# Query-side scores in half-size pieces, the router's front inside attention, and earlier requests for expert weights

## The chip, the cores and the metric

The kernel runs as one program on all 8 cores of a Trainium2 chip. Each core works on its own batch element of 2048 tokens; the cores exchange nothing. The metric is device time in microseconds (us) of the slowest core. Times of the kernel before: 2088.44, 2093.86 and 2096.79 us, median 2093.86 us.

## The reference

Two blocks follow one another, each `x = x + layernorm(f(layernorm(x)))`, for x of 8 x 2048 x 1024 in float32.

```
# attention: 16 heads of 64, chunks of W = 512 queries that see their own
# chunk causally and the whole chunk before it
scores = einsum(qc, kcat) / 8          # kcat = previous chunk, own chunk
out    = softmax(where(mask, scores, -inf)) @ vcat;   out @ w_out

# feed-forward: RMS norm, then a mixture of 8 experts, the best 2 per token
t      = x * rsqrt(mean(x*x) + eps) * norm_scale
logits = t @ gate_w + gate_b           # 1024 -> 8
w      = softmax(top_k(logits, 2))
h      = swiglu(t @ w1 + b1)           # 1024 -> 2 x 2048, clipped
y      = sum over experts of w * (h @ w2 + b2)
return x + y
```

## The kernel before

There are two blocks of instructions with a barrier between them: attention and the mixture of experts.

**Attention.** It is written as one list, `ORDER`, made by `schedule()`. Each item has a due time in steps; the list is sorted by it, and each engine walks the list and issues its own items in that order. A step g = 0 to 31 stands for one pair of heads in one chunk of 512 queries (8 pairs in each of 4 chunks; p = g mod 8). In step g the list holds:

- items `q`: the query-side scores of pair g, which serve only to find the row maximum. There are 8, one for each head and 128 queries, due 0.08 step apart. For each, TensorE writes up to 1024 keys into the one two-bank PSUM tile `psS` (L559, L560, mask L562), VectorE reduces it to a maximum (L379), and TensorE waits for that reduction before the next `q`. Then `shift` (L387, L389), `shiftT` (L568) and `shiftcopy` (L395, and two small DMAs at L267) put the negated maximum as two more rows under the queries.
- items `k` and `av` of pair g-2: key-side scores (L581, mask L584), the exponential on ScalarE (L474), and attention times values (L600). `rec` and `ao` normalize.
- projections for later steps: `qp`, `kp` (L511, bank `psP[0]`) and `v` (L523, bank `psP[1]`).
- in steps p = 3 to 6 of chunks 1 to 3, the output projection `o` of one 128-token tile of the chunk before (L540, bank `psP[1]`). `oevict` (L465) copies it to the one buffer `tmpa`; then `ostat`, `orstd`, `oadd` form the layernorm and the residual sum in `xre` (two tiles), and `x1s` (L280) stores it to DRAM as x1. For the last chunk the four tiles come after the last step.

Beside all this, GpSimd's queue converts the expert weights from float32 to bf16, DRAM to DRAM, with 16 large DMAs issued in the first 150 us (L316, L318). Loads of x (L259, L274), the small copies and the stores of x1 go through SyncE's queue.

**Between the parts** (the start of `sp_moe`, `pool_moe`, `dve_moe` and so on). x1 is read back (four DMAs of 2 MB); statistics of 16 tiles (L1010 to L1014); `qb` = (x - mean) * norm_scale (L1033); TensorE transposes it in float32 (L844), ScalarE and VectorE copy it out of PSUM, and TensorE multiplies by `gate_w` (L879). ScalarE writes the scaled tokens `t2r` (L952) and the normalized residual `xnr` (L959), which SyncE stores. GpSimd's queue meanwhile loads the first expert's `wupc`, `wupa`, and, once all gate products are done, `wdn`, `b1bc`, `b2bc`. A chain of small VectorE operations from L1043 on turns the logits into lists of tokens for 39 blocks of 128 rows (ready at `idx_ok`), after which `tokens(0)` gathers the first block.

**The experts.** Block b: four units of up-projection (L911), SwiGLU, and down-projection (L932). Units 0 and 1 read `wupa`, units 2 and 3 `wupc`. Weights come through indirect DMAs whose rows are out of range, and so skipped, when the expert doesn't change. `wupc` has a second half into which `stage(t, j)` fetches the next expert's 2 x 2 MB (from float32); `dve_home` (L1269) copies a half home at the end of every block. `cv = nb * (2 + j) - 4k` (nb blocks of this expert, k the block within it) asks for stage j when it lies in 0 to 3: at one half and three quarters of the expert's blocks.

## Time and profile before

| | |
|---|---|
| median of 3 runs | 2093.86 us |
| the profiled execution | 2088.01 us, span of its slowest core 2086.0 us |
| spans of the 8 cores | 2048.5 to 2086.0 us |
| busy in the span | TensorE 76%, VectorE 57%, ScalarE 35%, GpSimd 28% |
| attention, to the last `ao` | ends near 812 us |
| last gate product to first up-projection | 1002.7 to 1040.6 us |
| blocks of the experts | 1040.6 to about 1991 us |

The time of the profiled execution lies 2.0 us over its span: what is outside the first and the last instruction. A mean granted TensorE clock of 1.00 is 2.4 GHz, 0.50 is 1.2 GHz. Busy shares of a stretch say how much room an engine has there; the waits say who holds up whom.

### The profile page before, as it was taken

To read this page: it belongs to the slowest core of one execution; us is meant where nothing else is said; L and a number is where in the kernel's file an instruction comes from. 1 tells how busy PE (TensorE), PEld (TensorE's weight loads), DVE (VectorE), ACT (ScalarE), POOL (GpSimd) and SP (SyncE) were. 2 spreads that over 40 slices of the span, in tenths; PEclk is the share of its full clock that TensorE was granted. 3 is DMA by queue.
4 is the path that set the end of the run, shared out by engine and by line. 5 is a ranking of instruction groups with operands and counts; after the bars stand their busy time and mean duration, and the time that the engine had idled before them with its cause. 6 is when DMAs were issued, how large, how long until landed. Compare 5 with 4: busy or idle time off the path is not lost.

```text
span 2086.0 us, 28099 instructions; the slowest of 8 cores (2048.5 to 2086.0 us)
## 1 busy us (share of the span) xinstructions
PE 1583.7 (76%) x8168; PEld 746.8 (36%) x8168; DVE 1199.1 (57%) x1721; ACT 721.7 (35%) x1295; POOL 575.6 (28%) x481
## 2 busy tenths in 40 slices
PE   0667788888878876039478799997999969989930
PEld 0223233333323322039334344443444434444410
DVE  6355566546655652243554467565667656656747
ACT  0144355555555545025122133232232222323323
POOL 3000000000000000000133456564556644655525
PEclk9999999999999978555588899998999989999975
DMA  9999999999999901854469846959245987692295
GB/s 168 124 131 114 113 143 144 124 125 138 144 117 124 127 31 53 208 204 166 167 175 279 231 123 116 278 95 305 41 72 82 293 192 192 135 264 32 46 290 204
DMA packets 100496, 318.53 MB, mean 153 GB/s; under 512 B 40768, under 2 KB 46912, under 8 KB 92416
## 3 DMA queue, kind: packets, MB, share of 16 engines
q0 software_dynamic: 78352, 244.73, 64.0%
q1 hardware_dynamic: 22000, 72.01, 10.6%
q8 instruction: 75, 1.23, 0.3%
q14 instruction: 69, 0.57, 0.1%
HBM read 960.27 MB, written 116.92 MB: 516 GB/s over the span
## 4 chain that ended last, share of the span: by engine, by line
PE 53%; DMA 14%; DVE 13%; issue 7%; DVEq 6%; POOL 3%; ACT 2%; another core or an unknown queue 1%; ACTq 1%; POOLq 0%; SPq 0%
PE psU L911 18%; PE psY L932 9%; DMA wupa<-wub,dni 8%; DVE mxv L379 6%; PE psP L511 4%; PE psS L559 3%; PE psV L879 2%; PE psT L581 2%; DMA wdn<-wdb,dni 2%; PE psO L600 2%; PE psS L560 2%; PE psS L562 2%; DVEq L1252 2%; PE psP L540 2%; DMA xres<-x 2%
## 5 line engine op out<-in xcount | busy, mean ns | idle before, releaser
L911 PE MATMUL psU<-wupa,xfm 128*128 128x512 bf16 x1248 | 299.9, 396 | 74.6 <-DMA wupa<-wub,dni 73.2
L379 DVE TENSOR_REDUCE mxv<-psS 128x1 f32<-128x768 f32 (+7 forms) x256 | 228.2, 891 | 192.5 <-PE psS L562 191.2
L474 ACT ACTIVATE attnT<-psT 128x512 bf16<-128x512 f32 x448 | 222.0, 507 | 299.7 <-PE psT L584 131.7
L969 ACT ACTIVATE gt<-gt 128x512 f32<-128x512 f32 x156 | 98.3, 630 | 607.6 <-DVE gt L1225 607.5
L932 PE MATMUL psY<-wdn,hf 128*128 128x512 bf16 x1248 | 295.3, 380 | 6.4 <-DMA wdn<-wdb,dni 4.4
L911 PE MATMUL psU<-wupc,xfm 128*128 128x512 bf16 x1248 | 282.1, 379 | 0.0
L1225 DVE TENSOR_TENSOR gt<-psU,b1bc 128x512 f32<-128x512 f32 x156 | 107.7, 691 | 287.2 <-PE psU L911 285.0
L511 PE MATMUL psP<-t1fm,wqk 128*128 128x512 bf16 x512 | 182.8, 397 | 26.8 <-DVE kaug L373 22.4
L1269 DVE COPY wupc<-wupc 128x8192 bf16 x76 | 174.6, 2297 | 47.3 <-issue 26.6
L911 PEld LDWEIGHTS psU<-wupa,xfm 128*128 128x128 bf16 x1248 | 122.6, 101 | 219.4 <-issue 100.6
L778 POOL DMA_DIRECT2D wupc<-wuc x2 | 1.5, 769 | 701.0 <-DMA x<-xre 701.0
L932 PEld LDWEIGHTS psY<-wdn,hf 128*128 128x128 bf16 x1248 | 121.5, 98 | 154.7 <-issue 8.8
L758 POOL DMA_INDIRECT wdn<-wdb,dni x76 | 145.5, 1914 | 92.6 <-PE psY L932 73.1
L581 PE MATMUL psT<-qaug,kaug 128*128 128x512 bf16 x448 | 156.4, 350 | 17.4 <-ACT attnT L474 16.3
L911 PEld LDWEIGHTS psU<-wupc,xfm 128*128 128x128 bf16 x1248 | 118.6, 98 | 129.0
L600 PE MATMUL psO<-attnT,vbuf 128*128 128x512 bf16 x448 | 157.0, 351 | 0.2 <-ACT attnT L474 0.2
L769 POOL DMA_INDIRECT zt<-ysb,sidx x39 | 93.5, 2398 | 222.5 <-ACT ysb L998 202.7
L559 PE MATMUL psS<-kaug,qaug 64*128 64x512 bf16 x192 | 77.4, 403 | 72.9 <-DVE mxv L379 67.2
L975 ACT COPY hf<-psV 128x512 bf16<-128x512 bf16 x156 | 91.1, 584 | 80.0 <-PE psV L921 79.8
L1233 DVE SCALAR_TENSOR_TENSOR ht<-gt,lt 128x512 bf16<-128x512 f32 x156 | 108.4, 695 | 13.7 <-PE psV L921 1.5
L1226 DVE SCALAR_TENSOR_TENSOR lt<-psU,b1bc 128x512 f32<-128x512 f32 x156 | 106.1, 680 | 0.0
L844 PE MATMUL psU<-idf,qb 128*128 128x128 f32 x128 | 30.9, 425 | 93.1 <-DVE qb L1033 93.1
(232 smaller groups left out, 2176.3 us busy)
## 6 DMA issues: line engine op xcount, KB each, us to landing
wub<-wua POOLq DMA_DIRECT2D x8, 4096.0 KB, 378.7
wdb<-wdn POOLq DMA_DIRECT2D x8, 4096.0 KB, 414.5
xln<-x SPq DMA_DIRECT2D x16, 512.0 KB, 15.2
xre<-x SPq DMA_DIRECT2D x16, 512.0 KB, 13.5
x<-xre SPq DMA_DIRECT2D x16, 512.0 KB, 13.5
xres<-x SPq DMA_DIRECT2D x4, 2048.0 KB, 44.3
zt<-xnr SPq DMA_DIRECT2D x16, 512.0 KB, 2.7
x1b<-x SPq DMA_DIRECT2D x16, 512.0 KB, 12.6
```

Source lines behind the costliest of these rows:

```text
L379: e.tensor_reduce(mxv[:, 8 * (g % 2) + n:8 * (g % 2) + n + 1], psS[:, klo:512 + 128 * (n % 4 + 1)], AX.X, OP.max).then_inc(mx_ok, 1)
L474: e.activation(attnT[:, (u % NA) * W + qs:(u % NA + 1) * W], psT[u % 2][:, qs:512], AF.Exp).then_inc(p_ok, 1)
L511: mm = e.matmul(psP[0][:, :], wqk[:, m:m + 128], t1fm[c % 2][:, kc * W:(kc + 1) * W], start=(kc == 0), stop=(kc == KC - 1))
L559: e.matmul(psS[:, 0:512], q, kaug[0:64, h0:h0 + W], start=True, stop=True)
L581: mm = e.matmul(psT[u % 2][:, qs:512], kaug[:, h0:h0 + 128], qaug[:, q0 + qs:q0 + W], start=True, stop=(kq < 4))
L600: e.matmul(psO[hh][:, qs:512], vb[:, v0:v0 + 128], attnT[:, (u % NA) * W + qs:(u % NA + 1) * W], start=(n % nk == 0), stop=(n % nk == nk - ...
L758: e.indirect_dma_start(out=dst, out_offset=None, in_=table[:, :], in_offset=bass.IndirectOffsetOnAxis(ap=idx, axis=0), bounds_check=most, ...
L911: mm = e.matmul(psU[n % 2][:, g * 512:(g + 1) * 512], xfm[b % 2][:, kc * B:(kc + 1) * B], w[:, w0 + kc * 1024 + g * 512:w0 + kc * 1024 + ( ...
L932: mm = e.matmul(psY[:, t * 512:(t + 1) * 512], hf[m % 2][:, c * B:(c + 1) * B], wdn[u // 2][:, u % 2 * DW + c * D + t * 512:u % 2 * DW + c ...
L1225: e.tensor_tensor(g[:, :], ps[:, 0:512], b1bc[b % 2][:, u * 1024:u * 1024 + 512], OP.add).then_inc(g_ok, 1)
L1233: e.scalar_tensor_tensor(ht[n % 2][:, :], g[:, :], CSAT, l[:, :], OP.min, OP.mult).then_inc(h_ok, 1)
L1269: e.tensor_copy(wupc[:, j * UW:(j + 1) * UW], wupc[:, ds(src, UW)]).then_inc(cp_ok, 1)
```

## The change

1. **Scores in pieces.** `q` writes at most 512 keys: 16 pieces for a step of chunks 1 to 3 (previous and own keys apart), 8 in chunk 0. `psS` is used as two halves in turn, counted through all `q` and `shiftT` items (`TURN`), and an item waits only for the one two before it (`FREE`). The pieces are spread over 0.92 of a step; `shift`, `shiftT` and `shiftcopy` come 0.3 to 0.4 step later. One more small VectorE operation joins the two maxima.
2. **Router front inside attention.** For each tile, after `oadd`, in the list: statistics (`xstat`), two Ln/Exp pairs (`xrstd`, `xsinv`), `xn` into the buffer the projection came from (`otmp`: `tmpa`, or for the last chunk a quarter of `xln`), its store `xns`, `xq`, `t2`, its store `t2s`, and in two halves the transposes `qT`, one copy `qTe`, the gate products, and `ge`, through `psP[1]`. The stretch between the parts goes away, with its reload of x1. `oevict` of the next tile now waits for the store of `tmpa`. Both halves of `o` come last in their step, one after the other. `xr` moves 0.35 step later.
3. **First loads.** They are issued after the last stores, in the order `wupa`, `b1bc`, `b2bc`, `wdn`, `wupc`.
4. **Stages** are asked for at one quarter and one half.

```diff
-            for i in range(8):
-                add(g + 0.02 + 0.08 * i, "q", g, i)
-            add(g + 0.68, "shift", g)
-            add(g + 0.74, "shiftT", g)
-            add(g + 0.76, "shiftcopy", g)
+            dt, nt = 0.92 / pieces(g), 0.92 / pieces(min(g + 1, C * KC - 1))
+            for i in range(pieces(g)):
+                add(g + 0.03 + dt * i, "q", g, i)
+            add(g + 1.0, "shift", g)
+            add(g + 1.03 + 1.5 * nt, "shiftT", g)
+            add(g + 1.03 + 2.5 * nt, "shiftcopy", g)
...
-        if outs:
-            kinds.append(("o", c - 1, p - 3, 0))
...
         if outs:
-            kinds.append(("o", c - 1, p - 3, 1))
+            kinds += [("o", c - 1, p - 3, 0), ("o", c - 1, p - 3, 1)]
...
-        w = (0.95 - t0) / max(len(kinds), 1)
+        w = (0.85 - t0) / max(len(kinds), 1)
...
-    add(t - 0.3, "xr", c, j)
+    add(t + 0.05, "xr", c, j)
     add(t + 1.02, "ostat", c, j)
     add(t + 1.1, "orstd", c, j)
     add(t + 1.2, "oadd", c, j)
-    add(t + 1.6, "x1s", c, j)
+    add(t + 1.25, "x1s", c, j)
+    add(t + 1.26, "xstat", c, j)
+    add(t + 1.32, "xrstd", c, j)
+    add(t + 1.40, "xscale", c, j)
+    add(t + 1.46, "xsinv", c, j)
+    add(t + 1.48, "xn", c, j)
+    add(t + 1.5, "xns", c, j)
+    late = 0.42 if c < C - 1 else 0.0
+    add(t + 1.54 + late, "xq", c, j)
+    add(t + 1.56 + late, "t2", c, j)
+    add(t + 1.58 + late, "t2s", c, j)
...
+def gating(add, t, w, c, j, h):
+    add(t + 0.3 * w, "qT", c, j, h)
+    add(t + 0.45 * w, "qTe", c, j, h)
+    add(t + 0.98 * w, "gate", c, j, h)
+    add(t + 1.05 * w, "ge", c, j, h)
...
+    def otmp(c, j):
+        return tmpa[:, :] if c < C - 1 else xln[:, j * D:(j + 1) * D]
...
-                if h == 0 and tt >= 1:
-                    e.wait_ge(x1_ok, tt)
-                e.copy(tmpa[:, h * 512:(h + 1) * 512], out_bank(c, j, h)).then_inc(oe_ok, 1)
+                if h == 0 and 1 <= tt and c < C - 1:
+                    e.wait_ge(xn_st, 16 * tt)
+                e.copy(otmp(c, j)[:, h * 512:(h + 1) * 512], out_bank(c, j, h)).then_inc(oe_ok, 1)
...
+        e.wait_ge(xn_st, 16 * NT)
+        e.wait_ge(t2_st, 16 * NT)
+        e.wait_ge(wbf_st[0], 32)
+        for u in range(NP):
+            e.dma_start(out=wupa[u][:, :], in_=wub_d[u * 128:(u + 1) * 128, :]).then_inc(up_in[u], 16)
+        e.dma_start(out=b1bc[0][:, :], in_=b1_d[0:1, :].broadcast_to([128, U * 1024])).then_inc(b1_in[0], 16)
+        e.dma_start(out=b2bc[:, :], in_=b2_d[0:1, :].broadcast_to([128, D])).then_inc(b2_in, 16)
+        for j in range(NP):
+            e.dma_start(out=wdn[j][:, :], in_=wdb_d[j * 128:(j + 1) * 128, :]).then_inc(dn_in[j], 16)
         for j in range(NP):
             e.dma_start(out=wupc[:, j * UW:(j + 1) * UW], in_=wuc_d[j * 128:(j + 1) * 128, :],
                         max_dma_last_dim=8192).then_inc(up_in[NP + j], 16)
...
-            e.scalar_tensor_tensor(cv[:, :, j], s["nb"], float(2 + j), s["kk"], OP.mult, OP.add)
+            e.scalar_tensor_tensor(cv[:, :, j], s["nb"], float(1 + j), s["kk"], OP.mult, OP.add)
```

## Rows read from the trace of the kernel before

**Rows 1.** The span in 40 equal slices: share of the DMA engines.
```profile
DMA  9999999999999901854469846959245987692295
```

**Rows 2.** Busy time by stretch: PE, PEld, DVE, ACT, POOL, clock, DMA, GB/s.
```profile
88.00:232.00 144.00, 101.36 (x540) 40.77 (x538) 73.10 (x143) 55.33 (x122) 0.75 (x1) 0.96 1.01 119
...
468.00:594.00 126.00, 106.66 (x540) 42.19 (x539) 82.79 (x123) 67.11 (x144) 0.00 (x0) 0.93 1.01 138
...
925.00:1005.00 80.00, 77.60 (x372) 77.50 (x370) 28.79 (x36) 42.20 (x46) 1.62 (x4) 0.50 0.39 155
```

**Rows 3.** Waits of TensorE in attention, 63 to 812 us: total, times, longest.
```profile
PE psS L559 <- DVE mxv L379: 67.2, 111, 2.5
PE psP L511 <- DVE kaug L373: 22.4, 13, 1.9
...
PE psS L568 <- DVE hl L389: 13.1, 10, 1.7
PE psS L560 <- DVE mxv L379: 12.8, 22, 1.3
```

**Rows 4.** Groups of instructions by form, attention: the reduction at two widths.
```profile
L379 DVE TENSOR_REDUCE mxv<-psS 128x1 f32<-128x1024 f32 x48 | 58.8, 1225 | 25.4 <-PE psS L562 25.0
...
L379 DVE TENSOR_REDUCE mxv<-psS 128x1 f32<-128x512 f32 x16 | 11.1, 692 | 10.8 <-PE psS L562 10.7
```

**Rows 5.** Timeline of VectorE: last chunk's tiles, first logit operation, last index.
```profile
819.47 0.69 DVE L409 BATCH_NORM_STATS2 ost<-tmpa 128x6 f32<-128x512 f32 x1 [7.32 <-ACT tmpa L465]
...
821.94 0.81 DVE L420 TENSOR_SCALAR tmpa<-tmpa,ost 128x1024 f32<-128x1024 f32 x1 [0.67 <-ACT ost L438]
...
825.37 0.69 DVE L409 BATCH_NORM_STATS2 ost<-tmpa 128x6 f32<-128x512 f32 x1 [1.31 <-ACT tmpa L465]
...
1002.71 0.29 DVE L1043 TENSOR_TENSOR lg<-psV,ss 128x128 f32<-128x128 f32 x1 [5.87 <-PE psV L879]
...
1033.17 0.18 DVE L1178 CAST sidx<-tokf 128x39 int32<-128x39 f32 x1
```

**Rows 6.** The chain that ended last: one router tile, and the first up-projection.
```profile
929.00 1.80 PE psU L844 x8
930.80 3.21 PE psV L879 x16
...
1040.63 6.48 PE psU L911 x16
```

**Rows 7.** Groups by form, 845 to 1005 us: the router's large operations.
```profile
L1033 DVE SCALAR_TENSOR_TENSOR qb<-xres,xmv,nsb 128x1024 f32<-128x1024 f32 x16 | 20.3, 1277 | 0.4 <-ACT t2r L952 0.4
L959 ACT ACTIVATE xnr<-xres,xmr,xrr 128x1024 f32<-128x1024 f32 x16 | 19.9, 1242 | 0.0
L952 ACT ACTIVATE t2r<-qb,ss 128x1024 bf16<-128x1024 f32 x16 | 18.2, 1137 | 1.6 <-DVE qb L1033 1.6
...
L956 ACT COPY qT<-psU 128x512 f32<-128x512 f32 x16 | 9.3, 584 | 31.6 <-PE psU L844 31.6
```

**Rows 8.** Line 280, stores of x1: issue to landing over all 16.
```profile
DMA to landing us min/median/max: 2.7/13.5/19.5
```

**Rows 9.** DMA issues of 251 to 253 us, two back to back: us to landing.
```profile
xln<-x SPq DMA_DIRECT2D x1, 512.0 KB, 14.1
xre<-x SPq DMA_DIRECT2D x1, 512.0 KB, 20.5
```

**Rows 10.** Timeline of SyncE: first and last of four successive stores of x1.
```profile
502.25 0.33 SPq L280 DMA_DIRECT2D x<-xre  x1
...
581.08 0.33 SPq L280 DMA_DIRECT2D x<-xre  x1
```

**Rows 11.** Busy time by stretch: bf16 loads alone, and stage DMAs (columns as above).
```profile
1018.00:1023.00 5.00, 0.00 (x0) 0.00 (x0) 4.92 (x5) 0.00 (x0) 0.00 (x0) 0.50 0.99 328
1071.00:1080.00 9.00, 9.00 (x56) 4.54 (x54) 5.95 (x10) 3.35 (x6) 3.60 (x4) 1.00 1.03 218
```

**Rows 12.** Timeline: a stage request, and TensorE at two changes of expert.
```profile
1067.74 1.17 POOL L758 DMA_INDIRECT wupc<-wuc,sti  x1 [0.30 <-DVE lt L1226]
...
1103.13 5.94 PE L911 MATMUL psU<-wupa,xfm 128*128 128x512 bf16 x16 [18.47 <-DMA wupa<-wub,dni]
...
1327.29 6.50 PE L911 MATMUL psU<-wupa,xfm 128*128 128x512 bf16 x16 [4.51 <-DMA wupa<-wub,dni]
```

**Rows 13.** Waits, 1040 to 2020 us: total, times, longest.
```profile
PE psU L911 <- DMA wupa<-wub,dni: 73.2, 11, 18.5
```

More of the change, by code:

```diff
@@ L42, with pieces, piece @@
     KCUM.append(KCUM[-1] + units(_g))
+def pieces(g):
+    return 16 if g >= KC else 8
+PCUM = [0]
+for _g in range(C * KC):
+    PCUM.append(PCUM[-1] + pieces(_g))
+def piece(g, n):
+    return (n // 2, n % 2) if g >= KC else (n, 1)
 def key_tile(g, n):
@@ L100, in schedule @@
                     add(t + 0.24, "ao", g - 2, 2 * n // nu)
+        od, op = (g - 2) // KC, (g - 2) % KC
+        gated = g > 1 and od > 0 and 3 <= op < 7
+        if gated and g + 1 >= C * KC:
+            for h in range(2):
+                gating(add, g + 0.1 + 0.4 * h, 0.3, od - 1, op - 3, h)
         if last:
@@ L142, in residual, with score_banks @@
     add(t + 1.2, "oadd", c, j)
-    add(t + 1.6, "x1s", c, j)
-ORDER = schedule()
+    add(t + 1.25, "x1s", c, j)
[9 more added lines that the diff above has]
+    add(t + 1.58 + late, "t2s", c, j)
+    if c == C - 1:
+        for h in range(2):
+            gating(add, t + 1.6 + 0.2 * h, 0.2, c, j, h)
+def gating(add, t, w, c, j, h):
[3 more added lines that the diff above has]
+    add(t + 1.05 * w, "ge", c, j, h)
+ORDER = schedule()
+def score_banks():
+    turn, free = {}, {}
+    k, done = 0, {}
+    for what, *a in ORDER:
+        if what == "q":
+            key, done[k] = (a[0], a[1]), ("max", PCUM[a[0]] + a[1] + 1)
+        elif what == "shiftT":
+            key, done[k] = (a[0], "T"), ("copy", a[0] + 1)
+        else:
+            continue
+        turn[key] = k % 2
+        if k >= 2:
+            free[key] = done[k - 2]
+        k += 1
+    return turn, free
+TURN, FREE = score_banks()
 def build_nc():
@@ L281, in sp_attn @@
                             in_=xre[:, (j % 2) * D:(j % 2 + 1) * D]).then_inc(x1_st[j % 2], 16)
+            elif what == "xns":
+                c, j = a
+                tt = 4 * c + j
+                e.wait_ge(xn_ok, tt + 1)
+                e.dma_start(out=zt_d[tt * 128:(tt + 1) * 128, :], in_=otmp(c, j)).then_inc(xn_st, 16)
+            elif what == "t2s":
+                c, j = a
+                tt = 4 * c + j
+                e.wait_ge(t2_ok, tt + 1)
+                e.dma_start(out=t2_d[tt * 128:(tt + 1) * 128, :], in_=t2r[:, :]).then_inc(t2_st, 16)
     def pool_attn(e):
@@ L537, in pe_attn @@
                         e.wait_ge(oe_ok, 2 * (tt - 2) + h + 1)
-                    last[1] = (oe_ok, 2 * tt + h + 1)
+                    if c < C - 1:
+                        last[1] = (oe_ok, 2 * tt + h + 1)
                 s0 = (KC * c + dk) % NO * W
@@ L544, in pe_attn @@
                     mm.then_inc(o_mm, 1)
+            elif what == "qT":
+                c, j, h = a
+                tt = 4 * c + j
+                e.wait_ge(*last[1])
+                e.wait_ge(q_ok, tt + 1)
+                for kc in range(4):
+                    tr = e.transpose(psP[1][:, kc * 128:(kc + 1) * 128], qb[:, h * 512 + kc * 128:h * 512 + (kc + 1) * 128], idf[:, :])
+                tr.then_inc(qT_mm, 1)
+                last[1] = (qTe_ok, 2 * tt + h + 1)
+            elif what == "gate":
+                c, j, h = a
+                tt = 4 * c + j
+                e.wait_ge(qTe_ok, 2 * tt + h + 1)
+                if tt == 0 and h == 0:
+                    e.wait_ge(par_in, 32)
+                for kc in range(4):
+                    mm = e.matmul(psP[1][:, 0:E], qT[:, kc * 128:(kc + 1) * 128], gwt[:, (4 * h + kc) * E:(4 * h + kc + 1) * E],
+                                  start=(kc == 0), stop=(kc == 3))
+                mm.then_inc(g_mm, 1)
+                last[1] = (ge_ok, 2 * tt + h + 1)
             elif what == "q":
@@ L779, in pool_moe @@
                         max_dma_last_dim=8192).then_inc(up_in[NP + j], 16)
-        e.wait_ge(wbf_st[0], 32)
-        for u in range(NP):
-            e.dma_start(out=wupa[u][:, :], in_=wub_d[u * 128:(u + 1) * 128, :]).then_inc(up_in[u], 16)
-        e.wait_ge(g_mm, NT)
-        for i in range(2):
-            e.wait_ge(t2_st[i], 8 * NT)
-            e.wait_ge(xn_st[i], 8 * NT)
-        for j in range(NP):
-            e.dma_start(out=wdn[j][:, :], in_=wdb_d[j * 128:(j + 1) * 128, :]).then_inc(dn_in[j], 16)
-        e.wait_ge(xn_ok, NT)
-        e.dma_start(out=b1bc[0][:, :], in_=b1_d[0:1, :].broadcast_to([128, U * 1024])).then_inc(b1_in[0], 16)
-        e.dma_start(out=b2bc[:, :], in_=b2_d[0:1, :].broadcast_to([128, D])).then_inc(b2_in, 16)
         e.wait_ge(idx_ok, 1)
```

256 lines of the change are left out of this document (130 added, 126 removed).

## The prediction

> **What bounds the kernel now.** I read the views in this order.
>
> The strip of 40 slices, 52 us each, first [rows 1]. The DMA engines are full for the first 14 slices, to about 730 us: the float32-to-bf16 conversion of the expert weights. That matters for everything this change adds to attention's DMA traffic.
>
> Then busy time by stretch. In chunk 0 (88 to 232 us) TensorE is busy 101 of 144 us, VectorE 73 [rows 2]. In 468 to 594 us, which holds the four steps with an output projection, they are busy 107 and 83 of 126 us. So TensorE bounds attention loosely, with VectorE at 66% beside it. From 925 to 1005 us TensorE is full, but at a granted clock of 0.50 (1.2 GHz), on float32 transposes and gate products: a stage of its own.
>
> Then the waits. TensorE waits for the score reduction 67.2 + 12.8 us and for the shift 13.1 us, together 93.1 us; for the copy of the keys another 22.4 us [rows 3]. The timeline and the chain give the borders: the last `ao` ends at 812.15 us (819.47 less 7.32), logits start at 1002.71, the index is ready at 1033.4, and the first up-projection starts at 1040.63 [rows 5, 6]. So 190.6 us lie between attention's last pair and the logits. In the experts' 950 us TensorE waits 73.2 us for `wupa` [rows 13]; the rest is a steady pace that the change doesn't touch.
>
> **Part 1, scores in pieces.** What it can remove is the 93.1 us of waits, plus part of the 22.4, since `kp` now ends 0.15 step ahead of the next `qp` instead of 0.05. What it adds: a reduction costs 0.159 us plus 1.04 ns a column, from (1225 - 692)/512 [rows 4], so splitting adds 0.16 us x 192 = 31 us of VectorE over 24 steps, 1.3 us each. In chunk 0, with VectorE half idle, and in the steps without a projection I expect most of it back; in the steps with projections VectorE fills up, see part 2, and little comes back. I take 61 us of relief in all, a little over half of 93.1 + 22.4. `shiftcopy` moves from 0.76 to about 1.17, which leaves its DMAs 0.85 step, 22 us, before `k` reads them, against 13.5 us for a much larger store [rows 8]: cost nothing, and what would be late without that cover is TensorE at the first `k` of a step. Bounds: nothing, if VectorE takes over as the bound; 108 us, if every such wait goes.
>
> **Part 2, the router's work inside attention, 12 tiles.** TensorE: a tile's transposes take 1.80 us and its gate products 3.21 us at 1.2 GHz [rows 6], 5.0 in all, so 2.5 us at 2.4 GHz, which attention has most of the time [rows 2]: 30 us for 12 tiles, of which waits that exist cover some. The two halves of `o` now follow each other on one bank, so the second waits for a ScalarE copy of 0.58 us [rows 7] plus the way there, about 1 us x 12. Two gate halves hand `psP[1]` on through VectorE, another fraction of a microsecond each. I take 32 us net; bounds 0, all of it inside waits that exist, and 55. ScalarE gets 1.24 + 1.14 + 2 x 0.58 us [rows 7] and four one-column operations, about 4.4 us on the 14 it is busy in a step: covered. SyncE's queue gets two stores a tile; `xr`, issued 0.35 step later, keeps 1.15 step, 30 us, ahead of `oadd`. VectorE per tile: two statistics and their small companions 1.8 us (819.47 to 821.94, less 0.67 [rows 5]), `xq` 1.28, small ones 1.0: 4.2 us. On a step that VectorE fills for 0.66 x 26.3 = 17.3 us this and the 1.3 of part 1 make 22.8 of 26.3, so in-order waits will keep such a step near its present length. That is why I give those 12 steps no relief.
>
> **The new wait, the one that matters most.** `oevict` of the next tile waits on ScalarE until the store of `tmpa` has landed. In the list `xn` stands at t + 1.48, the store at t + 1.50, the next tile's `oevict` at t + 1.68 to 1.71: 0.2 step apart. Four stores of x1 lie 78.8 us apart in three steps [rows 10], so a step is 26.3 us and the cover about 5 us. A store of 512 KB lands in 13.5 us in the median, 2.7 when the conversion is over, 19.5 at worst [rows 8]. Of two back to back the second lands 6.4 us after the first [rows 9], and here `x1s` is issued 0.25 step earlier, and loads of x ahead of that. Behind the waiting ScalarE instruction are the exponentials `k`; TensorE has two banks of them and then stops, and VectorE after it. So it is on the path. It falls between tiles 0-1, 1-2, 2-3 of three chunks: 9 times. Low bound 13.5 - 5 = 8.5 us each while DMA is full; high 17 us, with 21.5 to land. I take 13 us for the six in chunks 1 and 2, as two or three transfers are in flight (nearer rows 9's second). In chunk 3 the conversion ends, though 9 MB of new stores push that end beyond 730 us; a store of 2.7 us doesn't show, and I take 2 us for the three. Together 6 x 13 + 2 = 80 us, bounds 50 and 150.
>
> The Trainium skill ("DMA: Bandwidth & Descriptors", "Queues, rings and completion order") says that each DMA engine takes the queue rows with work in turn, a packet at a time. With equal turns a store would get half of the 139 GB/s that the stretch moves [rows 2], 512 KB in 7.5 us, and land after 2.7 + 7.5 = 10 us; less the cover of 5 that is 5 us a tile for six tiles, and a sum of 1986 us. The 13.5 us of [rows 8] say that the turns are less than equal, and I go by them.
>
> **Part 3, the end of attention.** Today a tile of the last chunk takes 5.9 us (819.47 to 825.37) [rows 5], 1.3 of it waiting for an eviction that four buffers now take off: 4.6. Added, in series in one tile, since `ge` of one tile stands ahead of `ostat` of the next in VectorE's order: the second statistics and rstd 2.5 (819.47 to 821.94); the second factor, a round trip of 0.67 and four small operations, 1.3; `xq` 1.3; transposes and gate 5.0 [rows 6] at the low clock that this sparse stretch will have; two copies by ScalarE 1.2 [rows 7]; two `ge` 0.4. Sum 16.3 us, x 4 = 65. Logits then start at 819.5 + 65 = 884.7 instead of 1002.7 on today's clock: 118 us less. Bounds: 20 us a tile makes it 103; 12.5 us (full clock, some overlap) 133.
>
> **Part 3b, first loads.** They start with the last store, 2 us ahead of the logits. `wupa`, `wdn` (2.1 MB x 4), `b1bc` (2.1), `b2bc` (0.5) are 11.0 MB at 328 GB/s, 34 us; `wupc`, 4.2 MB from float32 at 218 GB/s, 19 us [rows 11]. So they end 51 us after the logits' start. Before, the index took 30.7 us and the first up-projection came 37.9 us after the logits. The gather of the first tokens goes into the same queue at 31 us, behind `wupc`, and lands at 51 + 4; with the transposes the first up-projection comes at 57. Cost 19 us, bounds 0 (the gather gets past) and 30.
>
> The same page ("Queues, rings and completion order") has descriptors of one ring taken in order, by which the gather stands behind all loads. The sum without that rule would be 19 us lower, a rival below.
>
> **Part 4, stages.** The wait at a change of expert is 18.5 us where both stages are asked for in the last block (request 1067.74, wait to 1103.13) and 4.5 us where none is [rows 12]. Counting 22 us a block between TensorE's waits (1103.13 to 1327.29 is 3 + 6 blocks and a wait), the experts have 2, 3, 6, 4, 9, 3, 5 and 7 blocks, and the large waits stand behind those of 2, 3, 4 and 3. With requests at one quarter and one half, those of 3 and 4 blocks lose theirs (about 10, 10, 6 us) and that of 2 half (8 us). Against it, an expert of 3 blocks asks in its first block, ahead of its own second `wdn`: about 10 us, twice. Net -12 us; bounds -35 (no such collision) and +10.
>
> **Sum.** Against the profiled execution's 2088.0 us: -61 + 32 + 80 - 118 + 19 - 12 = -60, so 2028 us. That execution lies 5.9 us under the median, so 2034 us is the prediction.
>
> **Rivals.**
> - *The store wait is covered.* ScalarE reaches `oevict` late anyway, or the store lands in 7 us: 15 us instead of 80. For it: ScalarE is busy for only 67 of 126 us and TensorE's other waits shift work. Against: one list orders both ends. 2034 - 65 = 1969 us.
> - *The gather gets past the loads.* 2034 - 19 = 2015 us.
> - *The pieces bring nothing*: VectorE, fuller by 31 + 50 us, is the bound and the relief of 61 us is missing: 2095 us, no change. For it 22.8 of 26.3 us; against it chunk 0, where VectorE is half idle.
> - *Slower.* One mechanism: SyncE's queue backs up. In the step with two loads, both stores and `t2s`, 2.3 MB at 512 KB in 6.4 us take 29 us, more than the step, and `xns` lands after four transfers, 13.5 + 3 x 6.4 = 33 us: 28 us exposed, x 9 = 252 instead of 80, 2206 us. It decides from (2104 - 1954)/9 = 16.7 us a tile. Against: only one or two steps of a chunk hold all five.
>
> **How the numbers follow.** Forecast 0.42, its own range 1995 to 2070. Store covered 0.26. Gather past 0.12. Pieces bring nothing 0.10. Slower 0.08. The remaining 0.02 is any larger gain. The range reaches from 1940, the first rival with 30 us more of relief, to 2100, just over the third. A measurement of this kernel tells 0.5% (10 us) from no change. Faster takes the forecast, two rivals, four tenths of the third, and the rest: 0.86; same 0.06; slower 0.08.
>
> **What would show it.** In attention, `psS` waits down to some 30 us; nine waits of ScalarE in the `tmpa` copy on the store, 8 to 17 us each; steps with projections at 26 us or more beside those. Four tiles of 16 us at the end; gather landing just after `wupc`. Experts of 3 and 4 blocks followed by waits near 5 us, and a new one for `wdn` or `dve_home` in first blocks. Wrong it would be if the store wait is not there, or if chunk 0 keeps its length.

## The result: 2% slower, and the profile after

The changed kernel takes 2143.34 us in the median of 10 runs (2136.67 to 2194.69) against 2102.84 us (10 runs) for the kernel before beside it. The ratio is 1.0212, 95% interval 1.0166 to 1.0258. Some executions of either kernel run at a lower granted clock on the cores of one die and are some per cent longer; the medians include them, this ratio and all ratios below leave them out. I had forecast 2034 us, faster, with a range that ends at 2100. The profiled execution after took 2139.16 us, with a span of 2137.4 us.

Four borders, taken on every core of the profiled execution and given as the median of the eight cores (the profile's printed core, 0, is up to 13 us later in attention than this median):

| us | before | after | difference | forecast |
|---|---|---|---|---|
| last `ao` starts | 814.0 | 950.3 | +136 | +51 |
| from there to the first logit | 189.0 | 86.2 | -103 | -118 |
| to the first up-projection | 37.8 | 64.5 | +27 | +19 |
| from there to the end | 1036.8 | 1017.4 | -19 | -12 |

The last three behave about as forecast. The first one holds 85 of the 101 us by which the sum is off: +136 where -61 + 32 + 80 = +51 had been summed.

Busy time by stretch in the kernel after (PE, PEld, DVE, ACT, POOL, granted clock, DMA share, GB/s), against [rows 2]. The second and fourth row are stretches with output projections in chunks 1 and 2, the third and fifth stretches without.

```profile
88.00:232.00 144.00, 117.93 (x548) 44.73 (x549) 73.08 (x155) 57.34 (x125) 0.75 (x1) 0.83 1.01 121
306.00:420.00 114.00, 75.41 (x337) 30.86 (x336) 57.48 (x122) 44.38 (x97) 0.00 (x0) 0.79 1.01 138
447.00:560.00 113.00, 104.39 (x525) 41.84 (x524) 72.94 (x148) 68.58 (x138) 0.00 (x0) 0.99 1.00 136
560.00:700.00 140.00, 87.11 (x383) 34.90 (x382) 67.76 (x142) 51.40 (x111) 0.00 (x0) 0.75 1.01 135
700.00:814.00 114.00, 106.69 (x523) 41.80 (x523) 69.97 (x141) 68.10 (x135) 0.00 (x0) 0.98 0.35 56
```

Read the counts as well as the times: 383 products in 140 us of the fourth row are 2.7 a microsecond, against 4.3 in [rows 2]. TensorE is busy 62% of that row, and at a granted clock of 0.75. VectorE is busy 48%, so it is not the bound that I had feared.

Waits in attention of the kernel after, TensorE's four largest and then ScalarE's one on a store (total, times, longest), against [rows 3]:

```profile
PE psP L715 <- ACT tmpa L607: 85.4, 12, 17.7
PE psS L766 <- DVE mxv L472: 29.1, 13, 3.1
PE psP L685 <- DVE kaug L465: 18.1, 12, 2.5
PE psS L759 <- DVE mxv L472: 8.8, 12, 1.6
```

```profile
ACT tmpa L607 <- DMA zt<-tmpa: 67.4, 6, 16.4
```

The waits of the scores for their reduction fell from 80 us (67.2 and 12.8) to 8.8. The transpose of the shift (L766) waits more than before, 29.1 instead of 13.1 us, so that some 44 of the 93 us on `psS` are left. A new and larger wait stands beside them: the output projection (L715) waits for the eviction of its bank (L607), which waits for the store of `tmpa`. ScalarE waits so six times, for 8.3, 16.4, 9.4, 8.5, 15.2 and 9.6 us, in chunks 1 and 2 and not in chunk 3, where the DMA share is down to 0.17 (814 to 860 us). Both as forecast, and 67.4 us is near the 80 that I gave it.

Here is one such wait, on the timelines of SyncE, ScalarE and TensorE, with the release in brackets:

```profile
357.08 0.33 SPq L368 DMA_DIRECT2D zt<-tmpa  x1
```

```profile
365.71 0.63 ACT L658 ACTIVATE rec<-rec 64x512 f32<-64x512 f32 x1
382.73 0.58 ACT L607 COPY tmpa<-psP 128x512 f32<-128x512 f32 x1 [16.39 <-DMA zt<-tmpa]
```

```profile
365.35 0.38 PE L779 MATMUL psT<-qaug,kaug 128*128 128x512 bf16 x1
383.46 0.59 PE L715 MATMUL psP<-woutb,aout 128*128 128x512 bf16 x1 [17.73 <-ACT tmpa L607]
383.98 0.60 PE L759 MATMUL psS<-kaug,qaug 64*128 64x512 bf16 x1
```

The same place in windows of 6 us:

```profile
364.00:370.00 6.00, 1.73 (x9) 0.56 (x7) 1.11 (x2) 1.82 (x3) 0.00 (x0) 1.00 1.02 146
370.00:376.00 6.00, 0.00 (x0) 0.00 (x0) 0.00 (x0) 0.00 (x0) 0.00 (x0) 0.57 1.03 169
376.00:382.00 6.00, 0.00 (x0) 0.00 (x0) 0.00 (x0) 0.00 (x0) 0.00 (x0) 0.50 0.93 154
382.00:388.00 6.00, 4.54 (x12) 1.43 (x13) 1.00 (x2) 1.68 (x3) 0.00 (x0) 0.51 1.05 110
```

The four large transfers that SyncE issues in this step, at 340.19, 340.81, 346.05 and 357.08 us, with the time from issue to landing:

```profile
xln<-x SPq DMA_DIRECT2D x1, 512.0 KB, 19.0
xre<-x SPq DMA_DIRECT2D x1, 512.0 KB, 27.4
x<-xre SPq DMA_DIRECT2D x1, 512.0 KB, 30.0
zt<-tmpa SPq DMA_DIRECT2D x1, 512.0 KB, 25.6
```

Three things are to be seen. First, the store lands 25.6 us after its issue. The four transfers land in the order of their issue, at 359.2, 368.2, 376.1 and 382.7 us, 7 to 9 us apart, so most of the 25.6 us is time behind the three ahead of it. The two waits of 15 and 16 us are on stores that have two loads of x issued 17 us ahead of them; the other four, 8.3 to 9.6 us, are on stores with one such load or none. Second, with ScalarE held, TensorE, VectorE and ScalarE all stand still for two whole windows. Third, when work resumes the granted clock is at 0.51, so a product of 512 columns takes 0.60 us where it took 0.38 before the wait. So such a wait costs more than its own length.

At the end of attention VectorE's timeline shows the tiles of the last chunk, against [rows 5]:

```profile
998.56 1.28 DVE L555 SCALAR_TENSOR_TENSOR qb<-xre,xst,nsb 128x1024 f32<-128x1024 f32 x1
1005.26 0.17 DVE L562 COPY lgr<-psP 128x8 f32<-128x8 f32 x1 [5.41 <-PE psP L736]
1009.75 0.16 DVE L565 TENSOR_TENSOR lgr<-lgr,psP 128x8 f32<-128x8 f32 x1 [4.32 <-PE psP L736]
...
1029.88 0.16 DVE L565 TENSOR_TENSOR lgr<-lgr,psP 128x8 f32<-128x8 f32 x1 [4.33 <-PE psP L736]
```

A tile takes 1029.88 - 1009.75 = 20.1 us, the far bound of my 16.3. From the end of `xq` (999.84) to the second `ge` are 9.9 us, where I had 6.6: the two halves go through one bank in series.

The chain of the kernel after from the index to the first experts, against [rows 6] and [rows 12]:

```profile
1081.70 28.92 DMA xtm<-t,gidx
...
1113.24 6.13 PE psU L1063 x16
...
1144.06 24.11 DMA wupa<-wub,dni
```

The gather lands after 28.9 us, behind the loads on its queue, as forecast. In the experts TensorE's waits for `wupa` are 40.0 us after, against the 73.2 of [rows 13].

### The profile page after: what moved, and what is told of

The parts are those of the page before. It is cut to its first block, busy times and chain, and to the rows that moved or that the text cites. A ratio compares the mean times of both kernels' runs of the same rounds, so it can differ in the third digit from the quotient of the medians.

```text
span 2137.4 us, 29155 instructions; the slowest of 8 cores (2083.1 to 2137.4 us)
## 1 busy us (share of the span) xinstructions
PE 1652.4 (77%) x8168; PEld 738.5 (35%) x8168; DVE 1233.6 (58%) x2043; ACT 743.1 (35%) x1371; POOL 582.3 (27%) x481
## 4 chain that ended last, share of the span: by engine, by line
PE 30%; DMA 12%; POOL 2%; issue 2%; DVEq 2%; DVE 2%; ACT 0%; POOLq 0%; ACTq 0%; SPq 0%
PE psU L1063 19%; PE psY L1084 9%; DMA wupa<-wub,dni 7%; DMA wdn<-wdb,dni 3%; DVEq L1347 2%; DMA xtm<-t,gidx 1%; PE psV L1073 1%; POOL wdn L933 1%; PE psV L1043 1%; POOL wupc L933 1%; DMA b2bc<-b,b2i 0%; DVE fst L1346 0%; DMA zt<-ysb,sidx 0%; POOL xtm L937 0%; POOL b1bc L933 0%
## 5 line engine op out<-in xcount | busy, mean ns | idle before, releaser
L472 DVE TENSOR_REDUCE mxv<-psS 128x1 f32<-128x512 f32 (+1 forms) x448 | 255.5, 575 | 309.4 <-PE psS L759 166.3
L685 PE MATMUL psP<-t1fm,wqk 128*128 128x512 bf16 x512 | 199.7, 425 | 23.4 <-DVE kaug L465 18.1
L1364 DVE COPY wupc<-wupc 128x8192 bf16 x76 | 174.7, 2299 | 43.6 <-issue 26.8
L779 PE MATMUL psT<-qaug,kaug 128*128 128x512 bf16 x448 | 165.5, 370 | 7.6 <-ACT attnT L648 5.4
L798 PE MATMUL psO<-attnT,vbuf 128*128 128x512 bf16 x448 | 162.9, 366 | 1.1 <-ACT attnT L648 1.1
L715 PE MATMUL psP<-woutb,aout 128*128 128x512 bf16 x192 | 76.4, 469 | 93.5 <-ACT tmpa L607 85.4
L697 PE MATMUL psP<-wvb,t1fm 128*128 128x512 bf16 x256 | 91.9, 399 | 6.6 <-DVE lgr L562 5.5
## 6 DMA issues: line engine op xcount, KB each, us to landing
x1b<-x SPq DMA_DIRECT2D x16, 512.0 KB, 13.5
zin<-zt SPq DMA_DIRECT2D x16, 512.0 KB, 12.8
```

What stands on the lines that cost most here:

```text
L472: e.tensor_reduce(mxv[:, m:m + 1], psS[:, b0:b0 + w], AX.X, OP.max).then_inc(mx_ok, 1)
L685: mm = e.matmul(psP[0][:, :], wqk[:, m:m + 128], t1fm[c % 2][:, kc * W:(kc + 1) * W], start=(kc == 0), stop=(kc == KC - 1))
L779: mm = e.matmul(psT[u % 2][:, qs:512], kaug[:, h0:h0 + 128], qaug[:, q0 + qs:q0 + W], start=True, stop=(kq < 4))
L798: e.matmul(psO[hh][:, qs:512], vb[:, v0:v0 + 128], attnT[:, (u % NA) * W + qs:(u % NA + 1) * W], start=(n % nk == 0), stop=(n % nk == nk - ...
L1364: e.tensor_copy(wupc[:, j * UW:(j + 1) * UW], wupc[:, ds(src, UW)]).then_inc(cp_ok, 1)
```

## The experiments

All ratios are to the kernel before on the same chip, with the 95% interval. "Last ao", "first logit" and "first up" are medians of the eight cores' traces, in us. They come from one profiled execution for each kernel, on several chips. Pairs of kernels with the same attention code differ in "last ao" by 0.3 (stages alone and before), 0.9, 3.4 and 4.1 us, so a difference of a few us there says nothing. The stretch "first up to end" is looser: the six kernels with the changed kernel's experts, first loads and routing have 1017 to 1029 us.

| kernel | ratio | last ao | first logit | first up | first up to end |
|---|---|---|---|---|---|
| before | 1 | 814 | 1003 | 1041 | 1037 |
| changed | 1.0212 [1.0166, 1.0258] | 950 | 1037 | 1101 | 1017 |
| stages alone | 0.9932 [0.9906, 0.9959] | 814 | 1002 | 1041 | 1026 |
| pieces alone | 0.9861 [0.9838, 0.9885] | 784 | 975 | 1014 | 1039 |
| pieces, packed | 0.9935 [0.9905, 0.9965] | 796 | 985 | 1023 | 1041 |
| pieces and layout | 0.9963 [0.9938, 0.9988] | 808 | 996 | 1035 | 1041 |
| pieces and stages | 0.9790 [0.9737, 0.9844] | 780 | 970 | 1008 | 1028 |
| changed, gather first | 1.0188 [1.0156, 1.0221] | 954 | 1040 | 1081 | 1040 |
| changed, 0.95 | 1.0112 [1.0073, 1.0150] | 941 | 1025 | 1092 | 1029 |
| changed, no gate | 1.0069 [1.0040, 1.0099] | 924 | 982 | 1049 | 1027 |
| changed, old scores | none | 963 | 1048 | 1114 | 1028 |
| two buffers | 0.9807 [0.9762, 0.9852] | 867 | 953 | 1019 | 1025 |
| two buffers, old order | 0.9770 [0.9705, 0.9835] | 855 | 939 | 1005 | 1028 |
| two buffers, old order, 0.95 | 0.9704 [0.9664, 0.9744] | 860 | 944 | 1011 | 1018 |
| two buffers, 0.95, gather first | 0.9757 [0.9714, 0.9801] | 873 | 957 | 998 | 1035 |
| two buffers, no gate | none | 829 | 886 | 954 | 1005 |
| two buffers, old order, gather first | 0.9697 [0.9666, 0.9727] | 856 | 941 | 983 | 1042 |

Two kernels have no ratio, as too few of their executions count; their borders are taken like all the others. The two kernels without the gate route the tokens otherwise, so only their borders up to the first logit can be compared.

**Stages alone.**

```
-            ... s["nb"], float(2 + j), s["kk"], OP.mult, OP.add)
+            ... s["nb"], float(1 + j), s["kk"], OP.mult, OP.add)
```

> The kernel before with the last part of the change alone: the expert weights of the next block are asked for at 1/4 and 1/2 instead of 1/2 and 3/4. The theory (my forecast, and the time from the first expert product to the end, which fell by 21 us in the changed kernel): 10 to 20 us faster than before, ratio 0.990 to 0.995, with the wait of TensorE on wupa falling from 73 us to about 40 to 50. Rival: the 21 us came from the rest of the change (the buffers and queue order at the start of the experts), and the stages alone are worth nothing: ratio within 0.3% of 1, wupa wait still about 70 us.

Measured 0.9932, 14 us, with borders unmoved up to the first up-projection and 11 us less after it. The waits of its profile after the first up-projection:

```profile
PE psU L911 <- DMA wupa<-wub,dni: 52.8, 15, 10.8
PE psY L932 <- DMA wdn<-wdb,dni: 8.2, 5, 2.6
```

The longest wait is 10.8 us instead of 18.5. The forecast of 12 us stands, and most of the changed kernel's 19 us is this; the rest is within the scatter of that stretch.

**Pieces alone.** The kernel before with `pieces`, `piece`, `score_banks` and the new `q`, `shift`, `shiftT` and `shiftcopy`, nothing else of the diff.

> The kernel before with the first part of the change alone: the query-side scores in pieces of at most 512 keys in two rotating halves, spread over the whole step. Theory A (from the changed kernel's trace): the waits of TensorE on the score bank go, but the granted clock in attention falls from about 0.96 to about 0.8 in chunk 0 and to about 0.85 to 0.9 after it, and the last ao of attention stays at 812 us within 10: ratio within 0.5% of 1. Theory B (my forecast): the relief is real, and it was the router's work in attention that ate it: last ao at about 750 us and a ratio of about 0.97. Theory C: the pieces themselves cost, last ao 830 us or later, ratio over 1.01.

Measured 0.9861 [0.9838, 0.9885], last `ao` at 784: 30 us gained, between theories A and B. Attention as one window, up to core 0's last `ao`, in the kernel before and with the pieces:

```profile
80.00:812.00 732.00, 580.94 (x2901) 224.15 (x2899) 406.80 (x620) 369.76 (x770) 0.75 (x1) 0.94 0.90 117
```

```profile
80.00:782.00 702.00, 617.93 (x2892) 227.55 (x2891) 430.45 (x835) 374.13 (x768) 0.75 (x1) 0.92 0.93 122
```

TensorE's idle time fell from 732 - 581 = 151 us to 702 - 618 = 84 us, by 67 us, and the forecast relief was 61. But the same 2,900 products took 37 us more busy time. The clock, 0.92 instead of 0.94 (0.89 instead of 0.96 in chunk 0), accounts for some 13 us of it (an estimate, 581 x 0.94/0.92 - 581). The other 24 us are products less tightly packed than before; why, these runs don't show. Short waits like these, at most 2.5 us each, weren't worth their length.

**Pieces, packed.**

```
-            dt, nt = 0.92 / pieces(g), 0.92 / pieces(min(g + 1, C * KC - 1))
+            dt = 0.64 / pieces(g)
...
-            add(g + 1.0, "shift", g)
+            add(g + 0.68, "shift", g)
```

> The kernel with the pieces alone, but packed into the first 0.64 of the step, and the shift at 0.68 to 0.76, as in the kernel before. Theory A: the relief comes from the rotation of the halves, and the spreading is what lowers the clock: last ao 10 to 30 us earlier than 784, ratio 0.972 to 0.982. Theory B: the relief needs the spreading, since VectorE's reductions of 0.7 us set the pace when the pieces are packed: last ao at 795 to 814, ratio 0.990 to 1.000. Theory C: neither matters, within 5 us of 784, ratio 0.984 to 0.989.

Last `ao` at 796, ratio 0.9935: theory B. Of the 30 us, 18 come from the second half of the bank and 12 from the spreading, each within some 4 us. The clock in chunk 0 is 0.90 here too, so it isn't the spreading that lowers it.

**Pieces and layout.**

```
-        w = (0.95 - t0) / max(len(kinds), 1)
+        w = (0.85 - t0) / max(len(kinds), 1)
...
-            kinds.append(("o", c - 1, p - 3, 1))
+            kinds += [("o", c - 1, p - 3, 0), ("o", c - 1, p - 3, 1)]
```

> The kernel with the pieces alone, and with the changed layout of a step: projections in 0.85 of the step instead of 0.95, and the two halves of the output projection side by side; the router stays after attention. Theory A: the layout costs by itself, last ao 15 to 35 us later than the 784 us of the pieces alone: ratio 0.993 to 1.003 (from 0.986). Theory B: it costs only with the router's work between the halves: last ao within 6 us of 784, ratio within 0.983 to 0.989.

Last `ao` at 808, 24 us later than with the pieces alone: theory A. Before any of the router's work is moved in, the room made for it has given back four fifths of the pieces' gain. It does so in the steps with output projections: from the first to the fourth store of x1 the three chunks take 82.3, 83.5 and 81.1 us, against 75.4, 77.1 and 70.7 with the pieces alone (medians of the cores).

**Pieces and stages.** Both edits above, on the kernel before.

> The kernel before with the pieces and the earlier stages, and without any of the router's work in attention. Alone they gave 0.986 and 0.993. Theory A: they add up, ratio about 0.979, so that the router's work in attention, with two buffers, is worth nothing at all (0.981). Theory B: they overlap, ratio 0.983 to 0.987, and the router's work with two buffers is worth a few us.

0.9790 [0.9737, 0.9844]: they add up (0.986 x 0.993 = 0.979). This is also the measure of the router's move: the kernel with both and with the move in it, two buffers (0.9807), is no faster than this one without it. By the borders the move takes 103 us off the end of attention and costs 83 us inside it and 27 at the first loads. Only the last kernel below, 0.9697, lies clear of this one's 0.9790.

**Changed, old scores.** The changed kernel with the score code and its places in the list taken from the kernel before.

> The changed kernel with the query-side scores as in the kernel before (eight products over both chunks in one double bank, in the first 0.6 of the step). Alone, the pieces gained 30 us (ratio 0.986). Theory A: they gain as much here, so this kernel is about 30 us slower than the changed one: ratio about 1.035. Theory B: with the router's work in attention the pieces lose what they gave (their clock fell to 0.83), and this kernel is as fast as the changed one or faster: ratio 1.005 to 1.02.

Last `ao` at 963, 13 us later than in the changed kernel, and spans with a median of 2139 against 2122 us; no ratio. That lies between the two theories: the pieces keep part of their gain beside the router's work, less than half of the 30 us.

**Two buffers.**

```
-    tmpa = sA("tmpa", [128, D], F32)
+    tmpa = sA("tmpa", [128, 2 * D], F32)
...
-        return tmpa[:, :] if c < C - 1 else xln[:, j * D:(j + 1) * D]
+        return tmpa[:, (j % 2) * D:(j % 2 + 1) * D] if c < C - 1 else ...
...
-                if h == 0 and 1 <= tt and c < C - 1:
-                    e.wait_ge(xn_st, 16 * tt)
+                if h == 0 and 2 <= tt and c < C - 1:
+                    e.wait_ge(xn_st[tt % 2], 16 * (tt // 2))
```

> The changed kernel with two buffers tmpa in turn for the attention output and its normalized rows, so that the eviction of the next tile's output doesn't wait for the store of this tile's. To make room, the norm scale is kept for 128 columns and read eight times over (the same instruction, on the same number of elements; the scale is one everywhere). Theory A: the store wait costs what its rows add up to, 67 us in 6 places, and 55 to 70 us come back: ratio to the kernel before of about 0.99 (from 1.021). Theory B: the wait only covers others (the single bank of the projections, the transposes of the router), and 10 to 30 us come back: ratio about 1.01. Theory C: with the wait gone the granted clock comes back too, and more than 80 us come back: ratio under 0.985.

0.9807 [0.9762, 0.9852], last `ao` at 867: 83 us earlier in attention, theory C. With the full norm scale this edit had not fitted into the on-chip memory (992 bytes a partition were left where `qT` needs 2048), so the kernel keeps the first 128 columns of the norm scale and reads them eight times over. It gives right results only for a scale that repeats like that, as the one used here does, all ones; the same holds for all kernels with two buffers below. The operation that reads the shortened scale takes 1.28 us in both kernels, so that the smaller array isn't what is seen. No wait on the store is left, and the two stretches with output projections on core 0 read:

```profile
306.00:420.00 114.00, 92.51 (x450) 40.51 (x459) 77.09 (x163) 62.37 (x134) 0.00 (x0) 0.92 1.01 145
560.00:700.00 140.00, 122.41 (x593) 51.03 (x604) 88.09 (x179) 78.51 (x159) 0.00 (x0) 0.93 1.01 137
```

The clock is back at 0.92 and 0.93, from 0.79 and 0.75. So the low clock of these stretches was a consequence of the wait, and the wait cost 83 us where its six rows add up to 67. The low clock can account for the difference: in the window of 382 to 388 us TensorE is busy 4.54 us at half the clock, work worth 2.3 us at the full one, and six such windows make 14 us (an estimate from one wait). This one buffer decides the sign of the whole change.

**Two buffers, old order.** The halves of `o` first and last in their step again.

> The kernel with two buffers tmpa, and the two halves of the output projection put first and last in their step again, as in the kernel before, instead of side by side at its end. With two buffers the last ao of attention is at 867 us (median of the cores), 83 us above the 784 of the pieces alone, and only about 26 of them are the gate's. Theory A: the halves side by side share one bank, so that the second waits for the eviction of the first (18 us in 12 waits on the trace), and their eviction comes late: the last ao falls by 15 to 25 us, ratio about 0.970 (from 0.981). Theory B: the order is worth nothing, and what is left is the work of the statistics and rows on VectorE and ScalarE: last ao within 5 us. Theory C: with the first half ahead, the router's work of the tile collides with it: up to 15 us later.

Last `ao` at 855, 12 us earlier, short of theory A's 15; the ratio's interval, 0.9705 to 0.9835, overlaps that of the two buffers alone. A second pair agrees in attention: with two buffers and 0.95, the old order has its last `ao` at 860 and the halves side by side at 873. So the order is worth 12 to 13 us.

**Two buffers, old order, 0.95.** The line of `w` changed as well.

> The changed kernel with two buffers tmpa and the whole layout of a step as before (projections in 0.95, halves of the output projection first and last). Theory A: the layout costs 24 us here too, as on the pieces alone: last ao at 840 to 848 (from 867), ratio about 0.970. Theory B: only the order counts here (855 with 0.85), as 0.95 with the halves side by side gave 873: last ao at 852 to 862, ratio about 0.977.

Last `ao` at 860, theory B: with the router's work inside, the old layout is worth 7 us, not 24. Its ratio of 0.9704 owes about 10 us to the experts' part, which this edit doesn't touch and which scatters by that much.

**Changed, 0.95.**

> The changed kernel with the projections of a step spread over 0.95 of it again instead of 0.85. Theory A: it is the squeezed projections that leave the end of each step thin and let the clock fall in chunk 0 (0.83 granted, against 0.89 with the pieces alone): the clock of chunk 0 returns to 0.89, its 15 to 20 us come back, and some 10 to 30 us over the whole kernel: ratio about 1.01. Theory B: the spread doesn't matter: last ao within 5 us, ratio about 1.02.

1.0112, last `ao` at 941, 9 us earlier: near the low end of theory A in attention, and less than the 21 us of the ratio, as the profiled execution (2135.47 us) was the slowest of the four. The granted clock of chunk 0 is 0.87 on core 0, from 0.83. With two buffers the same edit has its last `ao` 6 us later (873 in the table, beside a moved gather that acts after attention), so in attention it is no sure gain.

**Changed, no gate**, and **two buffers, no gate**: `gating` returns at once, and the logits are copied from the row, so that the results are not those of the reference. What is left out are eight transposes and sixteen gate products a tile, with their copies.

> The changed kernel without the gate's work on TensorE and around it (the eight transposes of a tile, the copy of them, the eight gate products, the two small evictions); the logits are the first eight elements of each row instead, so the routing is another one, and its time is to be read up to the end of attention. Statistics, normalized rows, stores and their wait stay. Theory A: each gating holds the single bank of the projections, and this is where the 84 us beside the store wait are: last ao 60 to 85 us earlier than in the changed kernel. Theory B: it is the small part, 10 to 30 us earlier, and the rest is the order of the output projections and the clock. My forecast had 32 us for all of the router's work, of which some 20 would be the gate's.

> The changed kernel with two buffers tmpa and without the gate's work on TensorE (transposes, their copies, gate products, evictions of logits; the logits are the first eight elements of each row, so the routing is another one and the time is read up to the end of attention). Theory A: the gate costs the same 26 us as beside the store wait: last ao at about 841, so that statistics and rows cost about 33. Theory B: without the store wait the gate is the main cost, 40 us or more: last ao under 828. Theory C: without the store wait the gate is hidden: last ao over 855.

Last `ao` 26 us earlier beside the store wait, 38 without it (867 to 829). The second lies on the border of its theory B. So the gate's work on 12 tiles costs 38 us, 3.2 a tile, and the store wait hid a third of it. TensorE's own time for it in the kernel with two buffers, core 0, 80 to 867 us:

```profile
L738 PE MATMUL psP<-gwt,qT 128*128 128x8 f32 x192 | 24.5, 254 | 0.1
L728 PE MATMUL psP<-idf,qb 128*128 128x128 f32 x96 | 19.1, 336 | 1.6 <-DVE qb L555 0.8 <-ACT vbuf L602 0.5 <-ACT attnT L650 0.2
```

That is 43.6 us for 12 tiles, 3.6 a tile, where halving the times at 1.2 GHz had given 2.5. In the last chunk the gate costs a further 28 to 29 us (first logit less last `ao`: 86 to 57).

**Changed, gather first.**

```
-        for j in range(NP):
-            e.dma_start(out=wupc[:, j * UW:(j + 1) * UW], ...
...
         tokens(0)
         tokens(1)
+        for j in range(NP):
+            e.dma_start(out=wupc[:, j * UW:(j + 1) * UW], ...
```

> The changed kernel with the loads of wupc (the second half of the first block's weights) put behind the first two gathers of tokens on the same queue. Theory A: the gather waited behind these loads, and the stretch from the first logit to the first expert product falls from 64 us to about 38 to 45, 20 to 25 us earlier for the end: ratio to the kernel before of about 1.01 (from 1.021). Theory B: the loads of wupc then come late for the units that use them, and the gain turns into a wait of the same size on wupc: ratio unchanged at about 1.02.

Its chain on core 0:

```profile
1064.80 6.65 DMA xtm<-t,gidx
...
1080.09 35.81 DMA wupa<-wub,dni
```

TensorE's waits for weights in its experts, core 0:

```profile
PE psU L1063 <- DMA wupa<-wub,dni: 52.9, 15, 11.5
PE psU L1063 <- DMA wupc<-wuc: 7.4, 2, 6.6
```

The gather takes 6.7 instead of 28.9 us, and the first up-projection comes 41 us after the first logit instead of 64. But the experts then take 1040 us, 11 to 23 us more than the kernels with the old place of the loads: the next weights take 35.8 us on the chain instead of 24.1. It is theory B, with the wait for the most part elsewhere than I had put it: `wupa` of the next blocks has 13 us more than in the changed kernel (40.0), and `wupc` of this one 7.4 us where there were none. The ratio of 1.0188 can't be told from the changed kernel's.

**Two buffers, 0.95, gather first.**

> The changed kernel with three mends together: two buffers tmpa, projections in 0.95 of the step, and the loads of wupc behind the first two gathers of tokens. Alone they gave 0.040, 0.010 and 0.003 of the ratio. Theory A: they add up, ratio about 0.967. Theory B: the second and third helped only beside the store wait, which is gone: ratio 0.976 to 0.982, as with two buffers alone.

0.9757 [0.9714, 0.9801]: theory B's value, if barely told from A's 0.967.

**Two buffers, old order, gather first**, the last, put together from what had helped.

> The changed kernel with two buffers tmpa, the halves of the output projection first and last in their step, projections in 0.85 of it, and the loads of wupc behind the first two gathers. Theory A: from the last ao of the kernel with two buffers and the old order (855 us), 83 us to the first logit and 41 us to the first expert product (both as measured), and 1027 to 1040 us of experts: spans of 2006 to 2019 us, ratio 0.965 to 0.972, faster than every kernel before it. Theory B: the earlier first product is given back in the experts as before, and the ratio is 0.974 to 0.978, as with either mend.

0.9697 [0.9666, 0.9727], 2036.29 us in the median: inside theory A's band for the ratio, with spans of 2028 us in the median, longer than its 2006 to 2019, as the experts took 1042. It is 3% faster than the kernel before and 5% faster than the changed one; "two buffers, old order, 0.95" at 0.9704 can't be told from it.

## Why the prediction was wrong, by its own steps

The forecast was a gain of 60 us; it became a loss of some 40. The medians of last `ao` form a ladder: before 814, pieces 784 (-30), layout 808 (+24), router's work with two buffers 867 (+59), one buffer 950 (+83). They add up to the +136. Another order of the rungs divides the middle otherwise: the router's work in the old layout ends at 860 (+76), and the new layout on top of it costs 7. What doesn't depend on the order is their sum, 83.

- **Part 1, pieces: -61, measured -30.** The failed step is that freed waits were taken at their length. The idle time fell by 67 us, but busy time rose by 37 for the same products. I also expected nothing in the steps with projections. With the pieces alone the first store of x1 comes 17 us earlier, so that chunk 0 and the steps just after it gave over half, as forecast. But from the first to the fourth store the three chunks with output projections gained another 2.3, 1.5 and 5.6 us (medians of the cores), and the steps between them only some 4 us.
- **Part 2, router's work in attention: +32, measured +83 (24 + 59).** This is the largest failure. The step that failed is twofold. The layout was costed at 12 us, 1 us a tile for two halves in a row on one bank, and that is what the order is worth (12 to 13 us); but the squeezing of the projections into 0.85 of the step was not costed at all, and on the pieces alone both together cost 24. The gate cost 38 us where its products were put at 30: the time at 1.2 GHz was halved to 2.5 us a tile, and TensorE was busy for 3.6. The rest, 59 - 38 = 21 us, falls on statistics, rows and how they meet the layout, which I had called covered; these runs don't divide it further. I also let existing waits cover part of the 42 us; nothing of that shows. The bound of 55 didn't hold.
- **The store wait: +80, measured 83**, from 67 us in six waits and 16 us more, which the lower clock after them can account for. Its place, its count outside chunk 3 and its cause were right, and its size right by luck, as the consequence for the clock was not in the sum. Three stores of normalized rows in chunk 1 took 13.2, 25.6 and 18.4 us to land, the last two longer than the 13.5 from [rows 8]; the forecast had them behind other transfers too.
- **Part 3, end of attention: -118, measured -103**, the far bound: 20.1 us a tile, of which the gate's two halves in series through one bank take 3 us more than I gave them.
- **Part 3b: +19, measured +27.** Right in kind. That the rival "gather gets past" is worth 19 us was wrong, as the three kernels with the gather first show: it brings the first up-projection 23 to 24 us nearer to the first logit, and the experts then take 1035 to 1042 us instead of 1017 to 1029, so that some 10 us or more of it comes back as waits for weights. The two pairs that differ in this alone have ratios lower by 0.002 and 0.007, within the intervals.
- **Part 4, stages: -12, measured -11 alone after the first up-projection, -14 by the ratio, -19 in the changed kernel,** of which up to 12 us can be scatter.

The sum of the steps by their measured sizes is -30 + 24 + 59 + 83 - 103 + 27 - 19 = +41 us.

The Trainium skill ("DMA: Bandwidth & Descriptors", "Queues, rings and completion order") has the engines take the queues in turn; with equal shares the forecast's working made a store land in 10 us, 2.7 + 7.5. A store of x1 with no large transfer of its queue in the 20 us before it (385.63 us, the kernel before) landed in 13.8 us, so that estimate was too low for one alone. Transfers behind one another landed 7 to 9 us apart, near the 7.5 us of equal shares (an estimate from the stretch's 139 GB/s, which the row has as 138). What made the stores late was less the share of their queue than what stood ahead in it. The same section has descriptors of one ring taken in order, said there of SyncE's and ScalarE's queues: the four landings above agree, and on GpSimd's queue the gather's 28.9 us behind the loads and 6.7 ahead of them fit the same rule.

Of the rivals, none came out. The slower one named SyncE's queue and 28 us a tile; the queue does lengthen the two longest waits, but the longest was 16.4. The kernel became slower through several terms that came out higher than summed, by 51, 31, 15 and 8 us, not through one mechanism beyond its bound. My range took the bounds of one term at a time, and that is why it ended at 2100.

## What to carry to other kernels

When work is moved into a stage whose queues are ordered by hand, give every buffer that a store reads a second one, above all where other transfers fill the DMA engines: a late store held ScalarE and with it every engine, and the one buffer cost 83 us, as much as all the moved work in attention with its layout. Don't read a wait's length as its worth: here 67 us of idle time in many waits of at most 2.5 us were worth 30, and 67 us in six waits of 8 to 16 us were worth 83. Compare idle time and busy time of the same instructions apart, and the clock after each wait. And cost the room that is made for moved work (a squeezed spread, two uses of one bank in a row) by itself, since here it cost 24 us with nothing moved in.

## What the runs showed of the hardware

- A standstill of 16 us is followed by some 6 us at a granted clock of 0.51 (1.2 GHz), with the product of 512 columns at 0.60 instead of 0.38 us. Stretches with two and three waits on the store (25 of 114 us and 33 of 140) had a clock of 0.79 and 0.75; the same stretches without them 0.92 and 0.93.
- Under a full conversion (DMA share 1.01) a store of 512 KB issued 11 us behind another and 16 us behind two loads landed in 25.6 us, and stores of x1 between 300 and 720 us in 15.0 to 30.0 us. The four transfers of SyncE's queue in that step landed in order, 7 to 9 us apart. With the share at 0.17 no wait on a store is left.
- The chunk 0 clock fell from 0.96 to 0.89 and 0.90 with the pieces, spread or packed, though TensorE waited less and was busy for 118 and 113 instead of 101 of 144 us. Why a busier stretch was granted a lower clock stays open.
